# The value projection in three parts, set around the halves of the sums over keys

## The edit

The product of the value projection is cut into three parts of four wide matmuls each, and `m_H` keeps only its waits, while the new `heads` issues its matmuls in two halves of eight heads. The new order in a step is: scores; the waits of `m_H`; waits of `p_v`, bias and the high passes of chunks 0 and 1; heads 0 to 7; the high passes of chunks 2 and 3; heads 8 to 15; the low passes; transposes of the context. No matmul is added or left out, and the two semaphores are raised by the same last matmuls as before.

```diff
@@ -350,6 +350,16 @@
             def bias(b, n):
                 mm(bank[b][:], ones_bf[:], bias3[:, n * E:(n + 1) * E], start=True, stop=False)
 
+            def high_part(b, high, n, lo, hi):
+                for c in range(lo, hi):
+                    mm(bank[b][:], high[:, c, :], w_high[n][:, c, :], start=False, stop=False)
+                    mm(bank[b][:], high[:, c, :], w_low[n][:, c, :], start=False, stop=False)
+
+            def low_part(b, low, n):
+                for c in range(CH):
+                    last = mm(bank[b][:], low[:, c, :], w_high[n][:, c, :], start=False, stop=c == CH - 1)
+                return last
+
             def product(b, high, low, n, first):
                 for c in range(CH):
                     mm(bank[b][:], high[:, c, :], w_high[n][:, c, :], start=first and c == 0, stop=False)
@@ -380,7 +390,13 @@
             def p_v(t):
                 edge(pe, t, (s.xhigh_sb, 0), (s.xlow_sb, 0), (s.VG_sb, 1), (s.QT_sb, 0), (s.fn1_sb, 4))
                 bias(4, 2)
-                product(4, x_high, x_low, 2, False).then_inc(s.v_ps, 1)
+                high_part(4, x_high, 2, 0, 2)
+
+            def p_v_next(t):
+                high_part(4, x_high, 2, 2, CH)
+
+            def p_v_last(t):
+                low_part(4, x_low, 2).then_inc(s.v_ps, 1)
 
             def p_VG(t):
                 pe.wait_ge(s.VT_sb, upto(t))
@@ -473,10 +489,12 @@
                 for j in range(4):
                     pe.wait_ge(s.C_sb[j], upto(t))
                 edge(pe, t, (s.c1_sb, 0), (s.acol_sb, 0), (s.y3_sb, 4), (s.x2T_sb, 2), (s.KT_sb, -2), (s.gs_sb, -1))
-                for h in range(H):
+
+            def heads(t, lo, hi):
+                for h in range(lo, hi):
                     last = mm(bank[6 + h // 8][:, (h % 8) * HD:(h % 8 + 1) * HD], Dx[t.parity()][:, h % 4, h // 4, :],
                               c1[:, h, :], start=True, stop=True)
-                last.then_inc(s.H_ps, 1)
+                return last
 
             def x_x2T(t):
                 pe.wait_ge(s.x2_sb, upto(t))
@@ -522,6 +540,14 @@
                     m_H(d)
                 if b.real():
                     p_v(b)
+                if d.real():
+                    heads(d, 0, H // 2)
+                if b.real():
+                    p_v_next(b)
+                if d.real():
+                    heads(d, H // 2, H).then_inc(s.H_ps, 1)
+                if b.real():
+                    p_v_last(b)
                     m_cT(b)
                 if c.real():
                     m_aT(c)
```

## The program it belongs to

```python
# block 1: attention between the tiles' tokens
q = (x @ Wq.T + bq).reshape(B, S, H, D)
k = (x @ Wk.T + bk).reshape(B, S, H, D)
v = (x @ Wv.T + bv).reshape(B, S, H, D)
...
att = jax.nn.softmax(qk, axis=-1)
out = jnp.einsum('bsht,bstd->bshd', att, v)
x = _layernorm(x + (out @ Wo.T + bo))
# block 2: mLSTM cross attention, k = v = ctx
qk = jnp.einsum('bhsd,bhtd->bhst', qh, kh) / jnp.sqrt(dh)
C = qk * D
normalizer = jnp.maximum(jnp.abs(C.sum(-1, keepdims=True)), jnp.exp(-max_log_D))
Cn = C / (normalizer + EPS)
h = jnp.einsum('bhst,bhtd->bhsd', Cn, vh)
x = _layernorm(x + hn)
# block 3: a choice among 8 experts of rank 8, then a layernorm
```

## Where the time went without the edit

| | before |
|---|---|
| time, median of 3 runs | 2005.21 us (2002.34 to 2016.72) |
| time of the profiled execution | 2007.69 us |
| span of the profiled execution | 2006.2 us |
| mean granted TensorE clock | 0.936 |
| TensorE matmul busy | 1854.5 us (92%) |
| VectorE busy | 1551.2 us (77%) |
| ScalarE busy | 778.7 us (39%) |
| GpSimd busy | 774.0 us (39%) |
| share of TensorE in the chain that ended last | 83% |

### One profiled run, no edit

How to read it: one execution, slowest core, us unless ns; L and a number is a source line. 1 busy time by engine, 2 the same in 40 slices (tenths; PEclk the granted TensorE clock), 3 DMA queues, 4 the chain that set the end, 5 groups by cost and what they waited for, 6 DMA issues and landing times.

```text
span 2006.2 us, 67466 instructions
## 1 busy us (share of the span) xinstructions
PE 1854.5 (92%) x27656; PEld 1536.5 (77%) x27656; DVE 1551.2 (77%) x3898; ACT 778.7 (39%) x2193; POOL 774.0 (39%) x779
## 2 busy tenths in 40 slices
PE   0889999999999999999999999999999999999985
PEld 0678888887887887788788878878878877887863
DVE  4456777888878788887888888777887788887776
ACT  1223344344434434443443444344344344344341
POOL 1124344344334334433433443343344344344342
PEclk9988898999989999999999999899998999999895
DMA  4111122212221221211222122212212212221110
GB/s 137 59 65 55 65 65 76 75 65 77 79 74 58 78 74 63 79 71 64 75 79 74 63 79 77 75 58 78 74 63 74 74 63 74 74 83 58 63 54 27
DMA packets 53829, 141.14 MB, mean 70 GB/s; under 512 B 8767, under 2 KB 10431, under 8 KB 45578
## 3 DMA queue, kind: packets, MB, share of 16 engines
q1 hardware_dynamic: 53770, 140.31, 20.4%
HBM read 122.98 MB, written 17.30 MB: 70 GB/s over the span
## 4 chain that ended last, share of the span: by engine, by line
PE 83%; DVE 6%; ACT 6%; issue 3%; SPq 1%; POOL 0%; DMA 0%; POOLq 0%; ACTq 0%; DVEq 0%
PE bank L477 13%; PE bank L355 13%; PE bank L356 13%; PE bank L358 12%; PE bank L347 8%; PE quad L467 4%; PE bank L434 3%; PE bank L446 3%; PE bank L491 3%; PE bank L503 3%; PE bank L448 3%; PE bank L351 2%; ACT x_high L563 2%; DVE x L931 1%; ACT gs L599 1%
## 5 line engine op out<-in xcount | busy, mean ns | idle before, releaser
L713 POOL TENSOR_TENSOR ex<-ex,w_rec 128x512 f32<-128x512 f32 x64 | 67.6, 1056 | 766.5 <-DVE w_rec L827 766.5
L621 ACT ACTIVATE Dx<-Mb,a_col 128x128 f32<-128x128 f32 x1024 | 312.8, 395 | 0.0
L725 POOL TENSOR_TENSOR h_rs<-h_ve,half_neg 128x16 f32<-128x16 f32 x64 | 201.3, 3146 | 220.9 <-DVE h_ve L913 220.9
L477 PE MATMUL bank<-c,Dx 128*128 128x33 f32 x2048 | 270.3, 295 | 16.5 <-ACT LT L651 14.5
L477 PEld LDWEIGHTS bank<-c,Dx 128*128 128x128 f32 x2048 | 262.9, 211 | 23.8 <-ACT LT L651 21.5
L594 ACT ACTIVATE x1T<-bank 128x512 f32<-128x512 f32 x64 | 38.3, 598 | 356.1 <-PE bank L347 356.1
L892 DVE SCALAR_TENSOR_TENSOR Dx<-quad,Dx 128x512 f32<-128x512 f32 x256 | 159.0, 683 | 11.4 <-PE quad L467 2.8
L739 POOL TENSOR_TENSOR rs<-ve,half_neg 128x1 f32<-128x1 f32 x192 | 106.0, 552 | 153.3 <-DVE ve L848 153.2
L718 POOL TENSOR_SCALAR_AFFINE_SELECT Dx<-Dx 128x512 f32<-128x512 f32 x256 | 160.1, 638 | 5.5 <-ACT Dx L621 5.5
L355 PE MATMUL bank<-wv_high,x_high 128*128 128x512 f32 x256 | 151.0, 590 | 0.0
L347 PE MATMUL bank<-id_sb,x 128*128 128x128 f32 x512 | 85.3, 290 | 54.9 <-DVE x2sq L933 53.0
(11 more groups left out here) (157 smaller groups left out, 4551.4 us busy)
## 6 DMA issues: line engine op xcount, KB each, us to landing
Mb<-m_rows SPq DMA_DIRECT2D x64, 1024.0 KB, 4.6
xb<-in_x SPq DMA_DIRECT2D x256, 64.0 KB
xr<-in_x SPq DMA_DIRECT2D x64, 256.0 KB, 2.6
cb<-in_ctx SPq DMA_DIRECT2D x64, 256.0 KB, 3.6
out_dram<-yo SPq DMA_DIRECT2D x64, 256.0 KB, 2.4
Dx<-in_wq SPq DMA_DIRECT2D x4, 256.0 KB, 4.7
Dx<-in_wk SPq DMA_DIRECT2D x4, 256.0 KB, 5.5
Mb<-in_wv SPq DMA_DIRECT2D x4, 256.0 KB, 6.2
```

Of the source, the lines that this page charges most:

```text
L477: last = mm(bank[6 + h // 8][:, (h % 8) * HD:(h % 8 + 1) * HD], Dx[t.parity()][:, h % 4, h // 4, :], c1[:, h, :], start=True, stop=True)
L621: last = go(Dx[t.parity()][:, j, n, :], Mb[t.parity()][:, h, :], ACT.Exp, bias=a_col[t.parity()][:, h:h + 1], scale=-1.0)
L725: tt(h_rs[:], h_ve[:], half_neg[:], ALU.pow).then_inc(s.hrs_sb, 1)
```

## On the chip

Faster: a run takes 3.0% less time than it did.

| | before | after |
|---|---|---|
| time, median of 3 runs | 2005.21 us | 1950.82 us |
| ratio to before, 95% interval | | 0.9695 (0.9597 to 0.9794) |
| span of the profiled execution | 2006.2 us | 1949.3 us |
| mean granted TensorE clock | 0.936 | 0.979 |
| lost clock, (1 - clock) x span | 128.4 us | 40.9 us |

By the ratio the changed kernel is faster by 3.05%. The third of its runs took 1995.32 us at a granted clock of 0.965; it is in the median and not in the ratio.

The account below looks back on a forecast made before the run. TensorE, busy for 92% of the span, was taken to bound the kernel. 2005.2 - 69.8 + 12 = 1947 us, and about 4 less for low passes and bias gave 1943 us, range 1922 to 1980 us.

Parts of the forecast that it names:

- The clock would stay up when wide passes cut the narrow work: TensorE's sums over keys: narrow work alone would last about 1.85 us at a time instead of 3.7 us, keeping the clock up.
- 69.8 us from the high passes of the value product: On TensorE, the value product's high passes would cost what the key product's cost, 69.8 us less, all on the path.
- 4 from bias and low passes: On TensorE, low passes and bias that ran at the lower clock would give back about 4 us more.
- Three new joins at 12 us: On TensorE, start-up where narrow and wide work newly meet: 36 us if paid at every join, a third allowed, 12 us.
- VectorE's transpose of the values slips 0.6 us: On VectorE, sums ending about 2.2 us later delay the transpose some 0.6 us; a 0.96 us wait absorbs it, nothing added.
- The change removes no instruction: On TensorE, the change only puts wide passes ahead of the sums and between their halves; no instruction is removed.

## Looking back

### Why the prediction was right, and what it missed

The time was forecast at 1943 us with a range of 1922 to 1980 us, and was 1950.82 us. **The main cause of the gain is TensorE's clock.** Before, scores and the sums over keys ran one after the other, 5.4 us, nearly all of it matmuls of 32 and 33 columns, and late in them or right behind them the granted clock fell to its lower level (1.2 GHz) in many steps: such a step took 29.75 or 31.4 us instead of 28.17 us. The mean granted clock rose from 0.936 to 0.979, which is (1 - 0.936) x 2006.2 - (1 - 0.979) x 1949.3 = 87.5 us of clock won back. At full clock a step lasts 28.2 us in both kernels, so the new order itself gains nothing. **A new cost took part of it:** 22.2 us in the profiled execution, and 38.2 us in another, in which TensorE stood idle at the head of its loop in iterations whose code was read again. With the loop moved by seven instructions and nothing else changed, the changed kernel had none of it and took 1924.24 us, 4.1% less than before (2008.39 us on that chip).

- *The clock would stay up when wide passes cut the narrow work.* Right. With wide passes whose result is not used in the same places, and the kernel's own work in the order of before, the clock was 0.981, and of some 120 us of added work only 47 us were paid. With the halves kept and nothing wide ahead of the first, the clock was 0.981 too (1932.74 us). With the sums in one piece behind eight wide passes, only about half of the gain was left (43.7 us against 84.2 us, both without idle stretches). With four unused wide passes between the halves alone, and the rest in the order of before, the clock still fell, at the beginning of those passes (0.943). The page "TensorE: Matmul & The Clock Gate" of the Trainium skill, Part 1, says that the clock has a half-rate and a full-rate state, and that recent activity releases the throttle. The trace agrees in the two levels, and in that the clock also fell at the end of idle stretches (of 3.0 to 3.2 us in the changed kernel). But the falls that the change removed came behind no idle time: they came in or behind scores and sums of 32 and 33 columns, and TensorE was busy for 28.70 of the 29.75 us of such a step.
- *69.8 us from the high passes of the value product, and 4 from bias and low passes.* The size was off in two ways. The high passes gave 64.4 us, the low passes cost 2.5 us more (73.4 to 75.9 us). But the sums gave 25.2 us (270.3 to 245.1 us): they had also run in part at the lower clock. The sum read the clock's price from the value product only. The whole loss of the kernel before, (1 - 0.936) x 2006.2 = 128.4 us, was there to be read as an upper bound; 87.5 us of it came back.
- *Three new joins at 12 us.* They cost nothing. From the start of sums and value product to their end, 6.61 us pass in both kernels at full clock: the first pass behind a half takes 0.33 instead of 0.23 us and the low passes 1.02 instead of 0.93 us, but each half takes 1.70 us instead of half of 3.60 us.
- *VectorE's transpose of the values slips 0.6 us, and its wait of 0.96 us takes that up.* Right in kind: it slipped by 0.43 us, and the wait shrank from 0.96 to 0.54 us.
- *"The change removes no instruction", and the sum has no term for the stream of instructions.* This is what it missed. The matmuls are the same, but the built program has seven wait instructions more ahead of TensorE's loop, which puts the loop from 7912 to 7919. The kernel before, given seven instructions of met waits and nothing else, got the same idle stretches (six of 3.65 us) and took 2066.90 instead of 2008.39 us. So they belong to the place of the loop and not to the new order: an order of the same matmuls without wide passes ahead of the sums, whose loop lies at 7912, had none and took 1932.74 us. The page "Runtime: NRT & Kernel Launch" of the Trainium skill, Instruction fetch mechanics, gives TensorE 128 KiB of instruction memory, 2048 instructions, refilled in 16 KiB blocks of 256. The runs agree with the blocks (0.69 MB in 42 reads are 16.4 KB each, and 42 x 256 would be about the whole stream of 10930 instructions once, with the loop held over its 27 iterations). The same section of the Trainium skill calls the cost of crossing into a new block mostly hidden, and says that a taken branch whose target is not in the current window of two blocks has to wait until the target is fetched. The runs agree that such a wait exists: it took 2.9 to 4.0 us, with nine reads for each, and 2.1 to 2.7 us in a kernel with added passes that had it in nearly every iteration. They do not agree on the window of two blocks, and there the measurement decides: the loop jumps back over 1757 instructions, nearly seven blocks, and in the kernel before it did so with no wait and no read.

That the forecast came so close is in part luck, because its misses offset each other: the joins were put too dear (12 us for nothing), the gain from the clock too low (74 against 87.5 us), and the idle stretches (22.2 us) were missing. How far they offset each other changes from run to run: the same kernel took 1950.82 us in one series and 1975.16 us in another, with 7 and 11 idle stretches in their profiles.

Two things stay open. Why an end of the loop at 204 modulo 256 instructions has its code read again in some iterations, one at 47 in nearly all, and one at 197 in none was not shown, nor whether it is the end that counts or the start. And which feature of the order holds the clock is not shown either: the order with halves and nothing wide ahead of them runs scores and heads 0 to 7 without a break, as does the kernel with four unused passes between the halves, and still kept its clock at 0.981 where the other had 0.943. It has eight wide passes behind them instead of four, and steps of 28.2 instead of 29.1 us; which of these decides was not tried.

### What to carry to other kernels

Where a busy TensorE runs matmuls of few columns in one long piece (here 5.4 us), look at the granted clock in and behind them; wide work that is there anyway, set between them, held it up here and cost nothing at the joins. Take (1 - mean clock) x span of the profile before as the upper bound of what such a change can gain, not the groups that are seen to be slow; here it was 128.4 us, of which about 35 us lay at the start and the end of the kernel and stayed. And when a loop is long, compare the reads of the instruction queue before and after every edit, however small: here seven wait instructions ahead of a loop of 1757 were worth 1.4 to 2.9% of the time.

### What the runs showed of the hardware that was not expected

- Seven instructions more in code that runs once made the kernel before 2.9% slower (2066.90 against 2008.39 us). With the loop's end at 197 modulo 256 there were 42 or 43 reads of code, at 204 between 96 and 186, at 47 there were 277. Each idle stretch at the head of the loop came with nine reads.
- Such an idle stretch costs twice: 2.9 to 4.0 us of standing still, and often a stretch at the lower clock from its end on (four of 7 in one profile of the changed kernel, ten of 11 in the other). In the kernel before with its loop moved, six stretches (21.9 us) came with 16.9 us more of lost clock.
- The clock falls in some steps and not in others of the same work: three successive steps of the kernel before took 28.17, 29.75 and 28.19 us. Where it did fall in the kernel with four unused wide passes between the halves of the sums, it stayed low until the end of the value projection, and the step took 33.8 instead of 29.1 us.
- 33-column passes between wide ones are slightly cheaper than in one long piece: two halves of 1.70 us against 3.60 us. The wide passes behind each half take it back (0.10 and 0.09 us more), so that the whole is 6.61 us in both orders.
